# Latent self attention: query items copied by ScalarE alone, input, bias and residual sums on GpSimd

## The diff under test

Three things change, all within the self attention. A query item (items 0 to 3) is copied whole, 128 x 512, by ACT; DVE no longer touches it, and its counter of items now counts eight of the twelve (SHARED). The sum "start" goes from DVE to POOL, where it stands after power4 and ahead of keep4 (in the last group also behind centre0). The two sums "resid" go from DVE to POOL, where they stand first in each list, ahead of mask0, and in the end's list ahead of scale1.

```diff
--- before.py
+++ after.py
@@ -526,6 +526,7 @@
         norms = Norms(nc, sb, var_ready, rstd_ready, NORMS, "s")
         pairs = GT
         QUERY, KEY, VALUE, ITEMS = 0, 4, 8, 12
+        SHARED = ITEMS - KEY
         TURN, SUMS = 7, 6
         HID = 4
         vec = lambda n: w["vec"][:, w["vec_of"]["L0_xattn_" + n]:w["vec_of"]["L0_xattn_" + n] + 1]
@@ -535,9 +536,9 @@
                    item8 item9 item10 item11"""
         ON_ACT = """turn3 exp0 exp1 hid0 hid1 hid2 hid3 exp2 features probs0 exp3 item0 att0 probs1 item1 att1 probs2 item2
                     att2 probs3 item3 att3 item4 turnq item5 item6 item7 item8 item9 item10 item11"""
-        ON_DVE = """resid shift0 shift1 normalise0 shift2 normalise1 shift3 take4 normalise2 normalise3 moments4 item0 item1 apply4
-                    item2 item3 moments5 apply5 start moments3 item4 item5 item6 apply3 item7 item8 item9 item10 item11"""
-        ON_POOL = "mask0 mask1 mask2 mask3 power4 keep4 power5 power3"
+        ON_DVE = """shift0 shift1 normalise0 shift2 normalise1 shift3 take4 normalise2 normalise3 moments4 apply4 moments5 apply5
+                    moments3 item4 item5 item6 apply3 item7 item8 item9 item10 item11"""
+        ON_POOL = "resid mask0 mask1 mask2 mask3 power4 start keep4 power5 power3"
         BEFORE = ("turn3", "hid", "mlp", "resid", "take4", "moments4", "apply4", "keep4", "moments5", "apply5", "turnq", "power4", "power5")
         NEXT = ("item", "features")
 
@@ -555,15 +556,15 @@
                         out0 turn_probs2 query2 sums2 out1 turn_probs3 query3 sums3 out2 out3 turned0 turned1 turnq"""
         LAST_ON_ACT = """turn3 exp0 exp1 hid0 hid1 hid2 hid3 exp2 probs0 exp3 query0 att0 probs1 query1 att1 probs2 query2
                          att2 probs3 query3 att3 turned0 turned1 turnq"""
-        LAST_ON_DVE = """resid shift0 shift1 normalise0 shift2 normalise1 shift3 take4 normalise2 normalise3 means0 query0 moments4 query1
-                         apply4 query2 moments5 query3 variances0 apply5 start means1 moments3 turned0 turned1 variances1 long0 apply3"""
-        LAST_ON_POOL = "mask0 mask1 clear mask2 mask3 power4 centre0 keep4 power5 scale0 split0 centre1 power3"
+        LAST_ON_DVE = """shift0 shift1 normalise0 shift2 normalise1 shift3 take4 normalise2 normalise3 means0 query0 moments4 query1
+                         apply4 query2 moments5 query3 variances0 apply5 means1 moments3 turned0 turned1 variances1 long0 apply3"""
+        LAST_ON_POOL = "resid mask0 mask1 clear mask2 mask3 power4 centre0 start keep4 power5 scale0 split0 centre1 power3"
         END_ON_PE = """long0 long1 long2 turn3 long3 hid0 hid1 long4 hid2 long5 hid3 long6 long7 mlp next0 next1
                        short0 short2 short4 short6 rest0 rest1 rows turnq"""
         END_ON_ACT = "turn3 hid0 hid1 hid2 hid3 long0 long1 long2 long3 long4 long5 long6 long7 next0 next1 turnq"
-        END_ON_DVE = """long1 resid long2 long3 long4 long5 long6 long7 take4 moments4 next0 next1 short0 short2 apply4 short4 moments5
+        END_ON_DVE = """long1 long2 long3 long4 long5 long6 long7 take4 moments4 next0 next1 short0 short2 apply4 short4 moments5
                         short6 rest0 rest1 rows apply5"""
-        END_ON_POOL = "scale1 split1 power4 keep4 power5"
+        END_ON_POOL = "resid scale1 split1 power4 keep4 power5"
         AHEAD = ("query", "turned", "long", "next", "short", "rest", "rows")
         ahead = w["ahead"]
 
@@ -592,7 +593,7 @@
 
             bank = n % 4
             if n < KEY:
-                return [[(queries[S * h:S * h + S, n, :], ps[S * h:S * h + S, bank, :])] for h in range(2)]
+                return [[(queries[:, n, :], ps[:, bank, :])], []]
             if n < VALUE:
                 block = lambda r: (keys[D * r:D * r + D, n - KEY, :, r, :], ps[D * r:D * r + D, bank, :].rearrange("p (b t) -> p b t", b=GB))
                 return [[block(0), block(1)], [block(2), block(3)]]
@@ -621,8 +622,20 @@
                                                w["later"][:, :].unsqueeze(1).broadcast_to([P, H, S]), ALU.mult).then_inc(masked, 1)
                         elif stage == "power3":
                             norms.on_pool(pool, x, 0, w["minus_half"])
+                        elif stage == "start":
+
+                            if not (isinstance(x, int) and x == 0):
+                                pool.wait_ge(x3_ready, x)
+                            pool.tensor_tensor(xo[:, :, :], w["x3"][:, bass.ds(x * GT, GT), :], wide_row(w, "L0_xattn_a1_li1_b"), ALU.add).then_inc(started, 1)
+                        elif stage == "resid":
+
+                            pool.wait_ge(n3_ready, x)
+                            pool.tensor_tensor(xo[:, :, :], xo[:, :, :], w["x3"][:, bass.ds((x - 1) * GT, GT), :], ALU.add).then_inc(residual, 1)
+                            pool.wait_ge(residual, x * 2 - 1)
+                            pool.tensor_tensor(xo[:, :, :], xo[:, :, :], wide_row(w, "L0_xattn_a1_li3_b"), ALU.add).then_inc(residual, 1)
                         elif stage == "clear":
                             pool.wait_ge(scored, GROUPS * pairs)
+                            pool.wait_ge(residual, x * 2)
                             pool.wait_ge(masked, x * pairs + 2)
                             context.clear(pool)
                         elif stage == "centre":
@@ -633,7 +646,8 @@
                             context.split(pool, p, p)
                         elif stage == "keep4":
 
-                            pool.wait_ge(x3_ready, x)
+                            if isinstance(x, int) and x == GROUPS:
+                                pool.wait_ge(x3_ready, x)
                             pool.tensor_copy(w["x3"][:, bass.ds((x - 1) * GT, GT), :], x3[:, :, :]).then_inc(x3_kept, 1)
                         else:
                             norms.on_pool(pool, x - 1, 1 if stage == "power4" else 2, w["minus_half"])
@@ -665,13 +679,12 @@
                             tt(prob[:, p, :, :], prob[:, p, :, :], spread(rden[:, p % 2, :], [P, H, S]), ALU.mult).then_inc(normed, 1)
                         elif stage == "item":
 
+                            if p < KEY:
+                                continue
                             dve.wait_ge(items_filled, (x + 1) * ITEMS + (p + 1))
                             for dst, src in item_parts(p)[1]:
                                 last = nc.vector.tensor_copy(dst, src)
                             last.then_inc(items_by_dve, 1)
-                        elif stage == "start":
-
-                            tt(xo[:, :, :], x1(), wide_row(w, "L0_xattn_a1_li1_b"), ALU.add).then_inc(started, 1)
                         elif stage == "moments3":
                             dve.wait_ge(started, x + 1)
                             dve.wait_ge(attended_pair, x * pairs + pairs)
@@ -681,12 +694,6 @@
                             if not (isinstance(x, int) and x == 0):
                                 dve.wait_ge(q_turned, x)
                             norms.apply(dve, x, 0, n0, xo).then_inc(n3_ready, 1)
-                        elif stage == "resid":
-
-                            dve.wait_ge(n3_ready, x)
-                            tt(xo[:, :, :], xo[:, :, :], w["x3"][:, bass.ds(y * GT, GT), :], ALU.add).then_inc(residual, 1)
-                            dve.wait_ge(residual, y * 2 + 1)
-                            tt(xo[:, :, :], xo[:, :, :], wide_row(w, "L0_xattn_a1_li3_b"), ALU.add).then_inc(residual, 1)
                         elif stage == "take4":
                             dve.wait_ge(residual, x * 2)
                             dve.wait_ge(mlp_done, x)
@@ -785,7 +792,8 @@
                                     pe.wait_ge(shifted, x * pairs + pairs)
                             if p >= 4:
                                 pe.wait_ge(items_by_act, (x + 1) * ITEMS + (p - 3))
-                                pe.wait_ge(items_by_dve, (x + 1) * ITEMS + (p - 3))
+                            if p >= KEY + 4:
+                                pe.wait_ge(items_by_dve, (x + 1) * SHARED + (p - KEY - 3))
                             if p < VALUE:
                                 weights = w["a1"]["wq" if p < KEY else "wk"][:, 4 * (p % 4):4 * (p % 4) + 4, :].rearrange("p h d -> p (h d)")
                                 last = nc.tensor.matmul(ps[:, p % 4, :], weights, (xnT if p < KEY else ynT)[:, :], start=True, stop=True)
@@ -799,7 +807,7 @@
                         elif stage == "scores":
                             if p < 2:
                                 pe.wait_ge(items_by_act, x * ITEMS + ITEMS)
-                                pe.wait_ge(items_by_dve, x * ITEMS + ITEMS)
+                                pe.wait_ge(items_by_dve, x * SHARED + SHARED)
                             else:
                                 pe.wait_ge(shifted, x * pairs + (p - 1))
                             for q in range(H // 4):
```

## What the kernel has to compute

```python
def _mha(x, y, wq, wk, wv, li1_w, li1_b, lnx_g, ..., causal):
    xn = _ln(x, lnx_g, lnx_b)
    yn = _ln(y, lny_g, lny_b)
    q = jnp.einsum('bsc,hcd->bhsd', xn, wq)
    k = jnp.einsum('btc,hcd->bhtd', yn, wk)
    v = jnp.einsum('btc,hcd->bhtd', yn, wv)
    a = jax.nn.softmax(jnp.einsum('bhsd,bhtd->bhst', q, k) * D ** (-0.5), axis=-1)
    ...                                   # causal mask, after the softmax
    o = jnp.einsum('bhst,bhtd->bhsd', a, v)
    ...
    x_out = x + o @ li1_w + li1_b                                            # "start", "moments3"
    h = jax.nn.gelu(_ln(x_out, ln3_g, ln3_b) @ li2_w + li2_b, approximate=False)
    return x_out + h @ li3_w + li3_b                                         # "resid", "take4"
x = _ln(xx, ln1_g, ln1_b)
x = x + _mha(x, x, ..., causal=True)                                         # "resid" adds x as well
x = _ln(x, ln2_g, ln2_b)                                                     # "apply4"
```

## The kernel as it stood

| | before |
|---|---|
| median of the timed runs | 1567.75 us |
| profiled execution: time / span | 1568.17 / 1565.3 us |
| PE / DVE / ACT / POOL busy, whole span | 90 / 68 / 47 / 36 % |
| 130 to 230 us (loop and following), busy of 100 us: PE / DVE / ACT / POOL | 83.9 / 93.7 / 56.4 / 28.9 us |
| 230 to 280 us (end of the self attention), busy of 50 us: PE / DVE / ACT / POOL | 28.2 / 41.1 / 13.0 / 30.0 us |
| granted TensorE clock: 130 to 230 / 230 to 280 / 280 to 330 us | 1.00 / 0.77 / 0.85 |
| one pass of the loop (mask of the same pair to the same) | 48.1 us |
| POOL mask multiply, 128 x 1024 f32 | 2.36 us |
| four DVE tensor_scalar of apply4, in the loop / at 235.74 us, while POOL ran two 128 x 832 tensor_tensor | 1.12 / 3.69 us |
| two DVE copies from PSUM at 86.17 us, with a POOL mask multiply from 86.22 us | 1.30 us |
| ACT copy of a query item, 64 x 512 / ACT copy of att, 128 x 512 | 0.58 / 0.58 us |

### Profiler output for the unedited kernel

One profiled execution on the slowest core, in us unless ns is written; L12 is line 12 of the kernel. 1 busy time (PEld: TensorE's weight loads), 2 busy tenths in 40 slices (PEclk: granted clock), 3 DMA queues, 4 the chain that ended last, 5 costly groups with the idle time before them and its releaser, 6 DMA issues. The chain is left out here.

```text
span 1565.3 us, 26244 instructions
## 1 busy us (share of the span) xinstructions
PE 1406.5 (90%) x10361; PEld 677.9 (43%) x10361; DVE 1061.7 (68%) x2090; ACT 729.7 (47%) x871; POOL 564.0 (36%) x453
## 2 busy tenths in 40 slices
PE   4688885799999999999999999999999877889887
PEld 3355663233333333333333333333333444566656
DVE  8679997676766666666666666666665047778684
ACT  1446552354455555555555555555554331233424
POOL 5113326243654344344344344344342022323120
PEclk9999997799999999999999999999999988899999
DMA  7000000301111121121121121121120000000000
GB/s 131 1 1 1 0 22 1 98 19 46 29 52 45 30 52 45 30 52 46 29 52 45 30 52 45 30 52 45 30 52 8 22 7 7 1 7 8 8 1 14
DMA packets 75780, 48.84 MB, mean 31 GB/s; under 512 B 39432, under 2 KB 66704, under 8 KB 75664
## 3 DMA queue, kind: packets, MB, share of 16 engines
q1 hardware_dynamic: 73776, 47.23, 12.3%
q10 hardware_dynamic: 1888, 0.01, 0.1%
HBM read 30.04 MB, written 1.18 MB: 20 GB/s over the span
## 5 line engine op out<-in xcount | busy, mean ns | idle before, releaser
L1446 ACT ACTIVATE cross_expd<-banks 128x1024 f32<-128x1024 f32 x384 | 390.0, 1023 | 398.6 <-PE banks L1512 396.9
L1512 PE MATMUL banks<-ahead_q,ahead_ctx_T 64*128 64x512 f16 x3072 | 393.2, 378 | 4.1 <-DMA ahead_q<-ahead_max_rows 1.8
L1529 PE MATMUL banks<-cross_expd,keys 128*64 128x512 f32 (+1 forms) x1664 | 392.5, 602 | 4.9 <-ACT cross_expd L1446 0.3
L1116 DVE TENSOR_REDUCE ahead_part_max<-banks 128x1 f32<-128x512 f32 x256 | 174.9, 683 | 193.9 <-PE banks L1063 192.6
L1512 PEld LDWEIGHTS banks<-ahead_q,ahead_ctx_T 64*128 64x128 f16 x3072 | 147.9, 94 | 151.8 <-DMA ahead_q<-ahead_max_rows 27.4
L1529 PEld LDWEIGHTS banks<-cross_expd,keys 128*64 128x64 f32 (+1 forms) x1664 | 109.7, 136 | 190.7 <-issue 167.3
L1117 DVE TENSOR_REDUCE ahead_part_max<-banks 128x1 f32<-128x512 f32 x256 | 174.2, 680 | 0.0
L967 POOL TENSOR_TENSOR keys<-keys,context_mean 128x832 f32<-128x832 f32 x32 | 50.6, 1580 | 340.1 <-DVE context_mean L1000 294.5
L1063 PE MATMUL banks<-ahead_ctx_T,ahead_q 64*128 64x512 f16 (+1 forms) x1024 | 151.0, 331 | 9.9 <-DVE ahead_part_max L1117 5.8
L976 POOL TENSOR_TENSOR context_rstd<-context_var,minus_half 128x13 f32<-128x13 f32 x32 | 77.7, 2428 | 168.7 <-DVE context_var L1006 168.7
L1120 DVE TENSOR_REDUCE ahead_part_max<-banks 128x2 f32<-128x512 f32 x128 | 88.1, 688 | 60.6 <-PE banks L1063 58.3
(11 more groups left out here) (265 smaller groups left out, 1947.4 us busy)
## 6 DMA issues: line engine op xcount, KB each, us to landing
ahead_q<-keys SPq DMA_DIRECT2D x120, 128.0 KB, 2.4
keys<-in_ctx SPq DMA_DIRECT2D x32, 384.0 KB
keys<-inverse_rows SPq DMA_DIRECT2D x64, 128.0 KB, 2.9
prep_x<-in_x SPq DMA_DIRECT2D x4, 256.0 KB, 4.8
li_a<-in_L_xattn_a_li_w SPq DMA_DIRECT2D x4, 256.0 KB, 4.2
ahead_q<-ahead_max_rows SPq DMA_DIRECT2D x64, 2.0 KB
attended<-in_L_ffn_expert_w SPq DMA_DIRECT2D x1, 1024.0 KB, 6.8
inverse_den<-attended SPq DMA_DIRECT2D x64, 2.0 KB, 2.0
```

Of the source, the lines that this page charges most:

```text
L1116: reduce(part_max[:, k, 0:1], bank, AX.X, ALU.max).then_inc(done, 1)
L1446: act.activation(expd[:, e:e + 2, 512 * (j % 2):512 * (j % 2) + 512], two, ACT.Exp, scale=SCORE_SCALE / QUERY_SCALE).then_inc(exp_done, 1)
L1512: last = nc.tensor.matmul(ps[:, SCORE + 2 * k + r, :], ctx_T[rows, slot_of(i), at:at + P], q[rows, slot_of(i), 512 * half:512 * half + 512 ...
L1529: last = nc.tensor.matmul(ps[CY * half:CY * half + CY, SUM, :], ctx_n[0:m, slot_of(i), j, :], expd[0:m, k, 512 * half:512 * half + 512], s ...
```

## Forecast, written ahead of the run

The prediction took VectorE (DVE) to bound the kernel where the change acts. Its terms, 3.8 + 0.7 + 1.2 = 5.7 us saved, led to a forecast of 1562.0 us, range 1558.0 to 1567.0.

## Measured

Change in run time: -0.32%.

The kernel took 1565.09 us in the median of 20 runs (1562.01 to 1571.53), the kernel before 1569.51 us (1567.14 to 1575.2, 20 runs). The ratio is 0.9968, with a 95% interval of 0.9958 to 0.9977: 5.0 us less, between 3.6 and 6.6 us (the two medians differ by 4.4 us).

A forecast was written before the change was run, and what follows sets the result against it.

The forecast's parts named there:

- the two loop passes: Loop passes of the self attention: query copies and start leaving VectorE save 1.9 us per pass, 3.8 us for two.
- the projections ahead of the first group: Prologue: the first group itself gains nothing as VectorE waits there, but its own projections give about 0.7 us.
- the end of the self attention: End: resid frees 2.1 us of busy VectorE; the later split of the context's scaling on GpSimd leaves about 1.2 us.
- the first two: Loop pass: first two query copies, 0.65 us each, hid a wait for power4 on GpSimd; only about 0.3 us back.
- the others: Loop pass: other two query copies, between the norm and the next moments on VectorE, count in full, 1.30 us.
- resid nothing in the loop: Loop: resid hid in VectorE's wait for the scores, so moving it gives nothing.
- 0.7 us for start: Loop pass: the sum start on VectorE counts in full, 0.7 us.
- up to 0.6 us: Loop: start and the copy behind it on GpSimd may hold VectorE's small tensor_scalar and power5 for up to 0.6 us.
- The other hold that it feared: Loop: start and the copy behind it on GpSimd may hold VectorE's small tensor_scalar, within the allowance of up to 0.6 us.

## Looking back

### Why the prediction was right, and where two of its terms were wrong

The kernel became 5.0 us faster (0.32%; between 3.6 and 6.6 us). The forecast was 1562.0 us from 1567.75 us, 5.7 us faster and within half a per cent, and the time came to 1565.09 us, inside its range of 1558 to 1567 us. The longer series of before has its median at 1569.51 us, which accounts for 1.8 of the 3.1 us by which the forecast was low. The forecast added three terms: 3.8 us for the two loop passes, 0.7 us for the projections ahead of the first group, and 1.2 us for the end of the self attention. The first is confirmed; the other two, 1.9 us together, were worth nothing. That the sum still came near 5.0 us is partly luck: about 1 us of the measured difference lies outside the two passes, and no run shows where.

**The main cause: in a loop pass VectorE reaches the sum of the attention's output 1.9 us sooner, as ScalarE and GpSimd have taken over query copies and the sum ahead of it.** TensorE has that output ready, and then VectorE, which works through its list in order, had still to finish the second norm of the group before, with the four query copies between its operations, and the sum "start" (input plus attention bias); it came 2.34 us late, and with the change 0.45 us late. The next group's scores wait for what follows on VectorE. A pass fell from 48.06 us to 46.08 and 46.16 us, 3.9 us in the two passes, against 3.8 us forecast. That alone lies in the measured interval of the whole time.

**Which part of the change does it.** With only the query copies moved, a pass takes 46.41 us and the kernel is 3.9 us faster (ratio 0.9975, 0.9962 to 0.9988). With only the two sums moved it takes 47.51 us. So the copies are the larger part, and of them the last two: with the whole change but these two back on VectorE a pass takes 1.09 us more, with the first two back only 0.34 us more. The prediction had put 0.3 us on the first two, which ran while GpSimd took the power for the norm, and 1.3 us on the others. Their work on VectorE is the same, 1.30 us for each pair; what differs is whether VectorE had to wait there anyway.

**Start gives 0.6 us, resid nothing in the loop.** Start alone moved to GpSimd shortens a pass by 0.5 us, both sums by 0.6 us; the forecast had counted 0.7 us for start. Resid, the two sums that add the input and the MLP bias, took 1.4 us of VectorE in each pass, but while it waited for the scores. The two parts don't add up: 1.65 us for the copies and 0.55 us for the sums make 2.2 us, and the pass lost 1.98 us. Some of it is given back where the prediction expected it (it allowed up to 0.6 us), on GpSimd: start and the copy of the group's result to x3 stand ahead of the power for the last norm, which began 0.43 us after its variance, not 0.08 us after as with the query copies moved alone. The other hold that it feared, of VectorE's small operation on the variance, did not occur: that took 0.17 us before and after. Putting the power ahead of that copy didn't win it back: the copy then ran beside four VectorE operations on SBUF, which took 1.38 us for 1.11 us, and a pass took 45.95 us. (The whole times with and without that exchange, 0.9960 and 0.9968 of before, have overlapping intervals.)

The Trainium skill, page SBUF — State Buffer, section Who interferes with whom, has one pair of SBUF ports shared between VectorE and GpSimd as an exclusive lock: a VectorE operation with at most one SBUF input and outside the two-port modes doesn't contend for it, and where two operations do contend, the second to issue is blocked until the first has ended. The runs agree. GpSimd's sums of 1.26 us left VectorE's eight copies from PSUM at 2.82 us, against 2.81 us without them. Of the four VectorE operations on SBUF behind the copy to x3 only the first was lengthened, to 0.61 us from 0.34 us, and it ended 0.08 us after that copy.

**The term for the prologue (0.7 us) was wrong.** The prediction counted a gain from VectorE's copies of the first projections. The timeline of before shows what VectorE waited for there (the rows are query copies and the keys behind them):

```profile
50.84 0.69 DVE L670 COPY self_queries<-banks 64x512 f32<-64x512 f32 x1 [1.01 <-PE banks L791]
...
52.54 0.69 DVE L670 COPY self_queries<-banks 64x512 f32<-64x512 f32 x1 [1.01 <-PE banks L791]
...
54.27 5.69 DVE L670 COPY keys<-banks 32x512 f32<-32x512 f32 x8 [0.17 <-PE banks L791]
```

The second and third copy, of 0.69 us each, came after 1.01 us of waiting for TensorE, and the keys after 0.17 us, so the copies delayed nothing. The cleanest pair is the kernel with only the query copies moved, where VectorE copies no query, and the one with only start moved, where it copies all four:

```profile
47.02 6.10 PE L795 MATMUL banks<-self_xnT,a_wq 128*128 128x512 f32 x8 [3.33 <-ACT self_ynT L728]
...
62.70 3.67 PE L812 MATMUL banks<-keys,self_queries 128*64 128x256 f32 x32 [1.76 <-DVE values L673]
```

```profile
47.40 6.10 PE L793 MATMUL banks<-self_xnT,a_wq 128*128 128x512 f32 x8 [3.34 <-ACT self_ynT L727]
...
63.07 3.67 PE L810 MATMUL banks<-keys,self_queries 128*64 128x256 f32 x32 [1.76 <-DVE values L675]
```

From TensorE's first query product to the first scores it is 15.68 and 15.67 us. The term is 0. The profiles of before and after do differ there, 15.93 against 15.17 us, but in TensorE's own eight query products (6.36 against 5.59 us): the first ones stand 0.85 us apart and the later ones 0.43 us, and the point at which the pace doubles moves from profile to profile. From the last query copy on it is 9.53 us before and 9.54 us after.

**The term for the end (1.2 us) was wrong.** It took VectorE for the bound there because it was busy without a gap, and so it priced the 2.1 us of resid; of these it took off 0.9 us, as the scaling of the second context, behind resid on GpSimd, would come to hold TensorE. Neither happens. With resid gone VectorE stands idle for 2.82 us until TensorE brings the next score, which stands in TensorE's list behind the MLP's first two products. Before, resid ran from 260.59 to 262.70 us, and TensorE was at those products meanwhile:

```profile
261.51 3.21 PE L848 MATMUL banks<-self_h3T,li_a 128*128 128x512 f32 x4 [0.18 <-ACT self_h3T L753]
264.66 0.39 PE L1063 MATMUL banks<-ahead_ctx_T,ahead_q 64*128 64x512 f16 x2
```

And the whole change with the last two query copies back on VectorE, resid on GpSimd:

```profile
262.10 3.12 PE L861 MATMUL banks<-self_h3T,li_a 128*128 128x512 f32 x4 [0.18 <-ACT self_h3T L765]
...
265.16 0.39 PE L1076 MATMUL banks<-ahead_ctx_T,ahead_q 64*128 64x512 f16 x2
```

From the turning of the first context (252.96 and 253.53 us) to the MLP's first product it is 8.55 and 8.57 us, and from the next score to the turning of the second (271.93 and 272.43 us) 7.27 us in both. The products between took 3.15 and 3.06 us, mostly at the clock's lower level, and that alone makes the stretches 18.97 and 18.90 us. With only start moved and with both sums moved the two outer parts are again equal (8.32 and 8.33 us, 7.28 and 7.27 us). So moving resid is worth nothing there: TensorE, with no gap over 0.1 us from that score to the second turning, sets the pace. The split of the second context ended 2.7 us before TensorE took it in the profile of after, and 1.2 us before it where the stretch was shortest, so it held nothing.

**What hides the gain in a single profile is the clock.** In the profile of after the stretch between the two turnings took 19.92 us, 0.95 us more than before, and with only the query copies moved 19.82 us. The view by windows (busy time of PE, PEld, DVE, ACT and POOL and, behind POOL, the granted clock; it was 0.50 in the 5 us ahead of this window in both) of the kernel with the last two query copies back, whose stretch began at 253.53 us and took 18.90 us:

```profile
263.00:268.00 5.00, 5.00 (x14) 1.55 (x12) 2.97 (x6) 2.41 (x4) 4.76 (x4) 0.86 0.00 0
```

and of after, whose stretch began at 249.81 us:

```profile
263.00:268.00 5.00, 4.94 (x27) 2.60 (x27) 4.68 (x8) 1.37 (x2) 3.90 (x6) 1.00 0.02 3
```

TensorE had stood idle for 13 us ahead of both, and was granted the lower level, 1.2 GHz, until 264.4 us in the first and 263.0 us in the second, which is 10.9 and 13.2 us into the stretch. After reached this point about 3.7 us sooner, but the clock rose only 1.5 us sooner, and its MLP's first two products took 3.71 us against 3.06 us. In a third profile, the whole change with the first two query copies back, the clock rose 12.5 us into the stretch, and it took 19.65 us. The same holds for the first group: the clock's lower level lasted 6.8 us in the profile of before and 10.2 us in that of after and in those of all six experiments, the one with only start moved among them (two of the six had 3.4 us more of it), and the group took 47.2 us against 47.7 to 49.3 us. As it came with start alone too, whose first group differs by one sum of 0.7 us, the profile of before was probably a lucky one in that stage; how often each kernel meets the shorter lower level was not measured. So no profile here can show whether the first group gains or loses anything by the change. The 1.1 us by which the timed difference of 5.0 us exceeds the 3.9 us of the two passes is within the interval, and its place stays open. One stretch behind the self attention goes the other way: VectorE pauses for 0.35 us between two small operations in after and not in before.

### What to carry to other kernels

Work taken off a busy engine gives back only what stood behind no wait of that engine: two pairs of copies of equal length, one just ahead of a wait for another engine and one behind the last, were worth 0.34 and 1.09 us. So follow the engine from the event that it comes late for (here the attention's output, which lay ready for 2.34 us until VectorE took it) back to its last wait, and count only what lies between; and for each stage where an engine looks full, ask what it would wait for if it were empty. A stage that holds an idle TensorE needs several profiles, or stretches at the same granted clock, before a microsecond in it is believed.

### What the runs showed of the hardware that I had not expected

- ScalarE copies a whole query item, 128 x 512 from PSUM, in 0.59 us, and the half of 64 rows took it 0.58 us: the split by partitions had saved ScalarE no time.
- The place of a small GpSimd copy (0.61 us) matters through VectorE: ahead of the power it delayed GpSimd's own list by 0.35 us, behind it it held the first of VectorE's four operations by 0.27 us.
- A VectorE operation on 128 x 4 numbers that takes 0.17 us by itself took 1.20 us beside GpSimd's mask multiply (135.19 us in before, 135.92 us in after) and ended 0.03 us after the multiply.
- The lower level of TensorE's clock that began 8 to 11 us before the turning of the first context lasted 20.5 us in three of the profiles and 23.9 us in two; in the other three it lasted 13.7 us and, after 3.4 us at the upper level, 3.4 us more. The kernels give TensorE the same work there in all eight, and the stretch between the turnings took 18.5 to 19.9 us.
